# Transposing a neighbour mask by DMA instead of on TensorE

**Profiler page.** One profiled execution on the slowest core, in us unless ns is written; L12 is line 12 of the kernel. 1 busy time (PEld: TensorE's weight loads), 2 busy tenths in 40 slices (PEclk: granted clock), 3 DMA queues, 4 the chain that ended last, 5 costly groups with the idle time before them and its releaser, 6 DMA issues.

```text
span 80.8 us, 1247 instructions
## 1 busy us (share of the span) xinstructions
PE 77.3 (96%) x487; PEld 67.4 (83%) x487; DVE 60.1 (74%) x99; ACT 41.2 (51%) x73; POOL 15.5 (19%) x23
## 2 busy tenths in 40 slices
PE   4999999999999999999999999999999999999980
PEld 1389969999699997778999888899988899988870
DVE  1079997999489899749995699998479999274450
ACT  6299959999968547443372333354512228220000
POOL 6100001999994940000000000000000000000000
DMA  0999992000000000000000000000000000002433
GB/s 0 329 339 322 343 396 89 8 0 0 0 0 0 0 0 4 8 0 0 0 4 0 0 0 0 0 8 0 0 0 0 0 0 0 0 0 104 162 131 130
DMA packets 2950, 4.80 MB, mean 59 GB/s; under 512 B 256, under 2 KB 1024, under 8 KB 2944
## 3 DMA queue, kind: packets, MB, share of 16 engines
q1 hardware_dynamic: 2944, 4.72, 16.6%
HBM read 3.67 MB, written 1.05 MB: 58 GB/s over the span
## 4 chain that ended last, share of the span: by engine, by line
PE 96%; DVE 1%; issue 0%
PE bank L427 29%; PE bank L387 19%; PE bank L453 19%; PE bank L458 18%; PE bank L473 4%; PE bank L418 2%; PE bank L408 2%; PE bank L402 2%; PE bank L421 1%; DVE feat L349 0%; DVE zeros L352 0%
## 5 line engine op out<-in xcount | busy, mean ns | idle before, releaser
L453 PE MATMUL bank<-mix,t_tail 128*128 128x512 f32 (+2 forms) x68 | 17.8, 384 | 0.0
L458 PE MATMUL bank<-mix,t_head 128*128 128x512 f32 (+2 forms) x68 | 17.6, 381 | 0.0
L427 PE MATMUL bank<-wt_tail,act_head 128*128 128x256 f32 x64 | 16.5, 285 | 0.0
L427 PE MATMUL bank<-wt_head,act_head 128*128 128x256 f32 x64 | 16.4, 283 | 0.0
L241 ACT ACTIVATE act_head<-feat 128x512 fp32r<-128x512 f32 x12 | 7.6, 632 | 16.8 <-DVE feat L337 16.8
L458 PEld LDWEIGHTS bank<-mix,t_head 128*128 128x128 f32 x68 | 12.5, 188 | 2.3
L330 DVE TENSOR_TENSOR t_tail<-bank,t_head 128x512 fp32r<-128x512 f32 x16 | 10.8, 688 | 4.6 <-ACT t_head L234 4.4
L453 PEld LDWEIGHTS bank<-mix,t_tail 128*128 128x128 f32 x68 | 12.2, 188 | 2.2 <-ACT mix L213 0.2
L234 ACT ACTIVATE t_head<-bank 128x512 fp32r<-128x512 f32 x16 | 9.4, 596 | 7.3 <-PE bank L427 6.4
L427 PEld LDWEIGHTS bank<-wt_tail,act_head 128*128 128x128 f32 x64 | 12.2, 191 | 0.2
L427 PEld LDWEIGHTS bank<-wt_head,act_head 128*128 128x128 f32 x64 | 12.2, 191 | 0.1
(11 more groups left out here) (44 smaller groups left out, 88.2 us busy)
## 6 DMA issues: line engine op xcount, KB each, us to landing
xyz<-ctx_dram SPq DMA_DIRECT2D x8, 256.0 KB, 4.5
feat<-x_dram SPq DMA_DIRECT2D x2, 512.0 KB, 7.9
out_dram<-feat SPq DMA_DIRECT2D x3, 256.0 KB, 2.0
wt<-wt_dram SPq DMA_DIRECT2D x1, 512.0 KB, 6.7
out_dram<-feat SPq DMA_DIRECT2D x1, 192.0 KB, 1.9
out_dram<-feat SPq DMA_DIRECT2D x1, 64.0 KB, 1.6
```

Source lines behind the costliest of these rows:

```text
L427: mm = pe.matmul(t_ps[b][m % H][:, j * D:(j + 1) * D], left_part[:, b, t, m * P:(m + 1) * P], right_part[:, layer, t, :], start=(start and ...
L453: pe.matmul(ps[:, cols], t_tail[:, b, m, t * P:(t + 1) * P], mix[:, b, m, cols], start=(m == 0), stop=False)
L458: mm = pe.matmul(ps[:, cols], t_head[:, b, m, t * P:(t + 1) * P], mix[:, b, m, cols], start=False, stop=(m == NT - 1))
```

**Starting point.**

| what | value |
|---|---|
| median of 3 runs | 82.71 us (82.39 to 83.41) |
| the profiled execution's own time | 82.55 us |
| its span | 80.8 us |
| TensorE matmul busy | 77.3 us (96%) |
| VectorE busy | 60.1 us (74%) |
| ScalarE busy | 41.2 us (51%) |
| GpSimd busy | 15.5 us (19%) |
| chain that ended last | TensorE 96% of the span |
| granted TensorE clock | 1.0 of full speed |
| DMA | 4.80 MB moved, mean 59 GB/s |

**Reference program.**

```python
sq = sum(xyz * xyz, axis=1)
d2 = sq[:, :, None] + sq[:, None, :] - 2.0 * einsum('bdn,bdm->bnm', xyz, xyz)
idx = top_k(-d2, 8)
for i in range(4):
    shortcut = points
    p = where(points >= 0, points, 0.01 * points)
    c = einsum('oi,bin->bon', w_center[i], p)
    gn = einsum('oi,bikn->bokn', w_neighbor[i], gather(p, idx))
    points = (c + gn.sum(axis=2)) / 9.0 + shortcut
```

**Modification.** All four tiles of batch 0 and tiles 0 and 1 of batch 1 are no longer transposed on TensorE. GpSimd adds -2^126 to the point's own element in `left`, SP's queue transposes the 128 x 512 bf16 tile from SBUF to SBUF (`left_t`), and ScalarE makes `mix` from `left_t`. Tiles 2 and 3 of batch 1 go through TensorE as before, into a bank each. TensorE's wait for batch 0's `mix` stands now ahead of the first `u` product.

```diff
+    DMA_TILES = [list(range(NT)), [0, 1]]
+    PE_TILES = [[r for r in range(NT) if r not in DMA_TILES[b]] for b in range(B)]
...
+        left_t = sb("left_t", [P, B * NT, NT, P], BF16)
...
-        mixt_ps = [bank[0:2], bank[6:8]]
+        mixt_ps = bank[6:8]
...
             for b in range(B):
+                for i, r in enumerate(DMA_TILES[b]):
+                    n = b * NT + r
+                    sp.wait_ge(self_added, n + 1)
+                    sp.dma_start_transpose(left_t[:, n, :, :], left[:, n, :]).then_inc(turned[b][i], 16)
...
+            def add_self(b, r):
+
+                n = b * NT + r
+                own = left[:, n, r * P:(r + 1) * P]
+                pool.wait_ge(left_ready, n + 1)
+                pool.tensor_tensor(own, own, taken_bf[:, :], ALU.add).then_inc(self_added, 1)
...
             add_squares(0, 2, square_sums_ready[1])
+            add_self(0, 0)
             wt_tails(0)
+            add_self(0, 1)
             first_tails(0)
+            add_self(0, 2)
             first_tails(1)
+            add_self(0, 3)
+            add_self(1, 0)
             ranks(1)
+            add_self(1, 1)
             wt_tails(1)
...
-            def mix_copy(b, r):
-                se.wait_ge(mixt_done, b * NT + r + 1)
-                se.activation(mix[:, b, :, r * P:(r + 1) * P],
-                              mixt_ps[b][r % 2][:, :].rearrange("p (m n) -> p m n", m=NT),
+            def turned_copy(b, r):
+                se.wait_ge(turned[b][DMA_TILES[b].index(r)], 16)
+                se.activation(mix[:, b, :, r * P:(r + 1) * P], left_t[:, b * NT + r, :, :],
+                              ACT.Relu, bias=margin[:, :], scale=TAKEN_SCALE).then_inc(mix_copied, 1)
+
+            def mix_copy(i, r):
+                se.wait_ge(mixt_done, i + 1)
+                se.activation(mix[:, 1, :, r * P:(r + 1) * P],
+                              mixt_ps[i][:, :].rearrange("p (m n) -> p m n", m=NT),
                               ACT.Relu, bias=margin[:, :], scale=TAKEN_SCALE).then_inc(mix_copied, 1)
...
             first_act_heads(1)
-            se.wait_ge(consts_ready, 5)
-            mix_copy(0, 0)
             first_act(1)
-            mix_copy(0, 1)
             half_norms(1)
             upper(1, 0)
             upper(1, 1)
             upper(1, 2)
-            mix_copy(0, 2)
+            se.wait_ge(consts_ready, 5)
+            turned_copy(0, 0)
             rows(1)
-            mix_copy(0, 3)
+            turned_copy(0, 1)
             t_heads(0, FIRST)
+            turned_copy(0, 2)
+            turned_copy(0, 3)
             t_heads(1, FIRST)
-            for r in range(NT):
-                mix_copy(1, r)
+            turned_copy(1, 0)
+            turned_copy(1, 1)
+            for i, r in enumerate(PE_TILES[1]):
+                mix_copy(i, r)
             act_heads(0, FIRST)
...
             gram_tiles(1, 1)
-            mix_tile(0, 0)
             gram_tiles(1, 2)
-            mix_tile(0, 1)
...
             gram_tiles(1, 3)
-            mix_tile(0, 2)
...
             mirror(1, 3)
-            mix_tile(0, 3)
             t_rest(0, FIRST, 0)
+            t_product(1, FIRST, 0)
+            pe.wait_ge(t_tail_ready[0], H)
             pe.wait_ge(mix_copied, NT)
-            t_product(1, FIRST, 0)
+            mixed(0, 0, slice(0, N), u_ps[0][0])
             pe.wait_ge(row_copied[1], 2)
-            mix_tile(1, 0)
-            mix_tile(1, 1)
-            pe.wait_ge(t_tail_ready[0], H)
-            mixed(0, 0, slice(0, N), u_ps[0][0])
-            mix_tile(1, 2)
+            mix_tile(0, 2)
             mixed_tails(0, 1, slice(0, N), u_ps[0][1])
             mix_tile(1, 3)
```

More of the change, by code:

```diff
@@ L108, in knn_message_passing @@
         left_ready = sem("left_ready")
+        self_added = sem("self_added")
+        turned = [[sem(f"turned{b}{r}") for r in DMA_TILES[b]] for b in range(B)]
         mixt_done = sem("mixt_done")
@@ L131, in _ @@
                 sp.dma_start(feat[:, b, :, :], x_dram[b].rearrange("(t p) n -> p t n", p=P)).then_inc(x_loaded[b], 16)
+            for b in range(B):
+                for i, r in enumerate(DMA_TILES[b]):
+                    n = b * NT + r
+                    sp.wait_ge(self_added, n + 1)
+                    sp.dma_start_transpose(left_t[:, n, :, :], left[:, n, :]).then_inc(turned[b][i], 16)
             for b in range(B):
@@ L409, in column_norms, with mix_tile @@
                           stop=True).then_inc(norms_done[b], 1)
-            def mix_tile(b, r):
-                n = b * NT + r
+            def mix_tile(i, r):
+                n = NT + r
                 pe.wait_ge(left_ready, n + 1)
-                if r >= 2:
-                    pe.wait_ge(mix_copied, n - 1)
                 for m in range(NT):
-                    out = mixt_ps[b][r % 2][:, m * P:(m + 1) * P]
+                    out = mixt_ps[i][:, m * P:(m + 1) * P]
                     mm = pe.matmul(out, left[:, n, m * P:(m + 1) * P], ident_bf[:, :], start=True, stop=(m != r))
```

**Estimate beforehand.** TensorE, busy for 96% of the span, was taken to set the time. Six tiles' 1.6 us less two waits left batch 1's product about 1.0 us earlier: 82.7 - 1.0 = 81.7 us, range 80.9 to 84.3.

**Effect.** The kernel now needs 1.4% less time.

The changed kernel takes 81.80 us (median of 5, 80.91 to 81.90) where the kernel before takes 82.99 us (82.39 to 83.63): a ratio of 0.9863, 95% interval 0.9817 to 0.9909. It is faster, by 1.2 us, which is less than the 2% that the forecast counts as the same. A second comparison on another occasion gave 81.26 against 82.98 us, 0.9778 (0.9706 to 0.9851), which lies on both sides of that 2%. The ratios here are not the quotients of the two medians beside them (81.26 / 82.98 is 0.979), but each of those quotients lies inside its interval. The profiled execution took 80.91 us with a span of 79.1 us, so it was the quickest of its five.

A forecast was written before the change was run, and what follows sets the result against it.

The forecast's parts named there:

- the 2% that the forecast counts as the same: Whole kernel: chance 0.59 of a time within 2%, 0.17 of faster by over 2%, 0.24 of slower by over 2%.
- 1.6 - 0.4 - 0.3: TensorE up to batch 1's product: 1.6 us from six tiles, less waits of 0.4 (batch 0) and 0.3 us (batch 1).
- One tile on TensorE: Mix tiles on TensorE: 0.27 us each, from two in 29.85 to 30.39 us; six worth 1.6 us.
- The landing of a transpose: Transposing DMA of 128 KB: 3.2 us, taken between a 64 KB store (1.6 us) and loads (4.5 us).
- GpSimd's add: GpSimd's 128-column add: 0.3 us by estimate, beside 1.26 us for a 512-column subtraction.
- The gaps on TensorE: TensorE waits for mix: batch 0's copy ends near 29.2, wanted near 28.8; batch 1 starts at 33.9, ready at 33.6.
- The second gap: Ahead of batch 1's product: last transpose lands at 31.7, copies end 33.8 or 33.9; TensorE ready at 33.6, starts 33.9.
- The way to the other side: Transposes of 6.5 us, or six serialising: batch 1 starts at 37.1, 2.2 us late, total 84.9; over 2% slower: 0.24.
- that second case: On the DMA path, the six transposes serialise; batch 1 starts 2.2 us late, total 84.9 us.

**Why the prediction was right, and where its terms were off.**

**The main cause.** The change made the kernel faster because six mask tiles no longer pass through TensorE, which sets the time. With as many idle products as the six tiles had put back and all else left as changed, the kernel took 83.29 us (1.0043 of before), and from a fixed early instruction to the end it needed 68.29 us, exactly as before, against 66.83 us with the change. With the DMA path left out as well as the tiles it needed 66.43 us. So the tiles are worth 1.86 us and the new path costs 0.40 of them; 1.46 us remain.

**The forecast total.** 81.7 us was forecast and 81.8 us measured at first, 81.26 us in a second comparison. Sign and cause were right. The closeness of the total owes something to chance: from the same early instruction on, the gain was 1.46 us in the profiles, not the 1.0 us forecast, and the medians scatter around it (1.2 and 1.7 us). The forecast was also taken from a median before of 82.71 us, which stood at 82.99 once two more executions were in; without those 0.3 us the total would have been further off. Of the forecast's sum, 1.6 - 0.4 - 0.3, near 1.0 us, the runs show 1.86 - 0.40.

**One tile on TensorE: forecast 0.27 us, measured 0.31.** The figure came from the stretch that two tiles filled, 0.54 us up to the start of the next product. But the four products behind them started their successors only after 1.01 us (30.39 to 31.40 us), and without the tiles in front after 0.93 us (28.89 to 29.82 us). So the two tiles cost 0.54 and 0.08 us, 0.62 together, 0.31 each. The forecast that 1.6 us was all there is to gain was 0.26 us short.

**The landing of a transpose: forecast 3.2 us, measured 2.4.** This is the term that was most off. The prediction had no transpose to look at and placed it between a 64 KB store (1.6 us) and the loads (4.5 us). All six landed 2.4 to 2.5 us after issue. The Trainium skill, "DMA: Bandwidth & Descriptors", section "Anatomy of one DMA", puts a fixed cost of some 2.0 us under each DMA that GpSimd issues. Here SP issues, and a transpose of 128 KB took 2.4 us in all; no run here splits that into a fixed part and the rest.

**GpSimd's add: forecast 0.3 us, measured 0.39 to 0.44.** The quarter of a 512-column subtraction left out what doesn't shrink with the columns. One bf16 add and the next operation start 0.39 us apart (17.52 to 17.91 us), a 512-column float32 one takes 1.25 us of the stream (19.55 to 22.05 us for two), so by estimate some 0.1 us is the same for both, if the type makes no difference. It made the last add of batch 0's four a little later.

**The gaps on TensorE: forecast 0.4 us and then 0.3 more, measured 0.33 and then none.** The prediction had TensorE wait ahead of batch 0's first product with `mix` and again ahead of batch 1's. The first wait made that product start 0.33 us later than with the path left out, and made its four instructions 0.06 us longer. That it came near 0.4 is in part a cancelling of errors. Counted from the same early instruction, ScalarE's last copy for batch 0 ended after 18.59 us, where the forecast has 19.0 (29.2 - 10.2): the landing was quicker by more than the adds were slower. But TensorE wanted it after 18.41 us, where the forecast has 18.6, and started only 0.15 us after the copy's end, which the sum had at nothing. The second gap did not come, because the last transpose landed in 2.4 us and not 3.2: the last of ScalarE's copies ended at 33.07 us and TensorE started at 33.16, and with the path left out the same 0.09 us lie between them. The chain GpSimd, DMA, three copies arrives just as TensorE does.

**The way to the other side: its size was right, and single transposes stay clear of it.** The prediction asked for a transpose of 6.5 us, or for the six to hold each other up, to start batch 1's product 2.2 us later than before and end at 84.9 us. Transposing every tile twice gave that second case: issues 1.31 us apart filled the queue, the copy of the last tile began 6.3 us after GpSimd was done with it (29.5 to 35.85 us), TensorE stood for 2.02 and 1.66 us, batch 1's product started 2.23 us later than in the kernel before (26.90 against 24.67 us from the same early instruction), and the kernel took 85.63 us. The six of the changed kernel need 1.2 us each and come at intervals of mostly 1.6 us and more, so they don't queue, but for the two that GpSimd releases together at 25 us. The Trainium skill, "DMA: Bandwidth & Descriptors", section "Rules for kernel authors", advises to issue a DMA early and to wait for it late, so that its fixed cost overlaps with work. The trace agrees for the first three tiles and the fifth, whose copies never waited, and not for the fourth and the sixth, whose copies waited 0.94 and 0.97 us.

**What stays open.** Executions of one kernel scatter by 0.7 to 1.4 us. The product that sums batch 0's squares, which the same instructions precede in every kernel here, began between 9.96 and 10.87 us in six profiles, so the stretch ahead of it, in which the loads land, differs by as much as 0.9 us. Which load does it wasn't traced, and whether it makes the executions of 81.7 to 81.9 us wasn't seen, as none of them was profiled.

**What to carry to other kernels.**

Where one engine is busy for 96% of the span, work moved off it is worth its full time, if the path that replaces it lands before that engine asks for it; price both from a fixed instruction ahead of the change, as the start of a run moves by as much as the gain. Price an operation from its first start to where the stream is back in its old rhythm, not to the next start. A transpose on the DMA queue is cheap when single and early; its limit here is the issue, 1.2 to 1.3 us for 128 x 512 bf16, so count issues per queue before counting bytes.

**What the runs showed of the hardware that was not expected.**

- A transpose of a 128 x 512 bf16 tile (128 KB) from SBUF to SBUF occupied SP's queue for 1.19 us and landed 2.4 to 2.5 us after issue. Issued without a pause, one began every 1.31 us, which is 100 GB/s (131,072 bytes in 1.31 us) with the DMA engines 46% busy. The Trainium skill, "DMA: Bandwidth & Descriptors", section "Latency and other measured facts", tells of 261 GB/s for one kernel's transposes with a non-contiguous middle dimension; for tiles of this size the measurement here decides, and it is well under half of that.
- ScalarE reads the transposed mask from SBUF in 0.72 us where it read PSUM in 0.69 us (the kernel before, at 34.08 us): the copy gained nothing from its new source, although the elements are half as wide.
- Four float32 products of 512 columns take longer to pass, from their first start to the next one's, behind a disturbance: 1.01 and 1.00 us behind ten bf16 products of 128 columns, 0.99 and 1.01 us behind a wait, 0.93 us, in the one trace that has it, behind float32 products of 256 columns without a wait. Ten bf16 products so cost 0.08 us beyond their own 0.54 us.
